# Macaron block (FFN, linear causal attention, FFN): the planes of two of three normalisations turned by DMA instead of TensorE

### What does this kernel compute?

```
def ffn(x, wr, wi, bias):            # w sparse, but held dense
    y = real(ifft(fft(x) @ complex(wr, wi)))
    return y + bias
def attn(h, wq):                     # 16 heads of 64, causal, no softmax
    q = h @ wq ; k = v = h
    return tril(q @ k.T) @ v
x = x + 0.5 * ffn(layernorm(x), wr, wi, bias)
x = x + attn(layernorm(x), wq)
x = x + 0.5 * ffn(layernorm(x), wr, wi, bias)
```

### Which lines change?

For the first and third normalisation (k = 1 and 3) ScalarE and VectorE make U and V from nA in token layout, side by side in a tile tk of 128 x 2048 float16; two such tiles take turns. One DMA transpose on SyncE's queue (sy_turn) moves a whole tk tile into one of three pT buffers with the features on the partitions. The 64 turns of these tiles on TensorE are gone, and so are the waits on ps_T for them; the second normalisation keeps its turns on TensorE. The order on VectorE and ScalarE is moved: rounds of both next tiles stand together ahead of the query copies, the norm of tile b stands behind the first FFN's addition, and in the prologue the planes of tiles 0 and 1 are made as soon as their norm is there.

```diff
--- before.py
+++ after.py
-        m_t = {k: sem("m_t%d" % k) for k in (1, 2, 3)}
+        m_t2 = sem("m_t2")
+        m_dt = [sem("m_dt%d" % i) for i in range(3)]
...
-        E0(nc.sbuf_tensor("pad1", [128, 4096], F32))
+        tk = [E0(nc.sbuf_tensor("tk%d" % j, [128, 2048], F16)) for j in range(2)]
+        E0(nc.sbuf_tensor("pad1", [128, 2048], F32))
...
-        pU = [E0(nc.sbuf_tensor("pU%d" % j, [128, 1024], F16)) for j in range(2)]
-        E0(nc.sbuf_tensor("pad3", [128, 1024], F32))
-        pV = [E0(nc.sbuf_tensor("pV%d" % j, [128, 1024], F16)) for j in range(2)]
+        pT = [E0(nc.sbuf_tensor("pT%d" % j, [128, 2048], F16)) for j in range(3)]
         sbias = E0(nc.sbuf_tensor("sbias", [128, 1024], F32))
-
-        pU.append(E0(nc.sbuf_tensor("pU2", [128, 1024], F16)))
-        pV.append(E0(nc.sbuf_tensor("pV2", [128, 1024], F16)))
...
+        def sy_turn(sy, k, g):
+            i = RPOS[k, g]
+            if i >= 3:
+                kk, gg = RING[i - 3]
+                sy.wait_ge(m_f[kk], gg + 1)
+            sy.wait_ge(m_pu[k], g + 1)
+            sy.wait_ge(m_pv[k], g + 1)
+            sy.dma_start_transpose(pT[i % 3][:, :].rearrange("p (f q) -> p f q", q=128),
+                                   tk[g % 2][:, :]).then_inc(m_dt[i % 3], 16)
...
+            sy_turn(sy, 1, 0)
+            sy_turn(sy, 1, 1)
...
-            for g in range(NG):
-                sy.wait_ge(m_e[3], g + 1)
-                sy.dma_start(d_out[128 * g:128 * (g + 1), :], R[g % NSLOT][:, :]
-                             ).then_inc(m_do[g % NSLOT], 16)
-                if g + NSLOT < NG:
-                    sy.wait_ge(m_do[g % NSLOT], 16 * (g // NSLOT + 1))
-                    sy_load(sy, g + NSLOT)
+            for P in range(NP + 1):
+                a, b, a1, a2, b2 = 2 * P - 2, 2 * P - 1, 2 * P, 2 * P + 2, 2 * P + 3
+                if P:
+                    sy_turn(sy, 3, b)
+                    for g in (a, b):
+                        sy.wait_ge(m_e[3], g + 1)
+                        sy.dma_start(d_out[128 * g:128 * (g + 1), :], R[g % NSLOT][:, :]
+                                     ).then_inc(m_do[g % NSLOT], 16)
+                if P < NP - 1:
+                    sy_turn(sy, 1, a2)
+                    sy_turn(sy, 1, b2)
+                if P:
+                    for g in (a, b):
+                        if g + NSLOT < NG:
+                            sy.wait_ge(m_do[g % NSLOT], 16 * (g // NSLOT + 1))
+                            sy_load(sy, g + NSLOT)
+                if P < NP:
+                    sy_turn(sy, 3, a1)
...
-        def pe_transpose(pe, k, g, src):
-            pe.wait_ge(m_n[k], g + 1)
+        def pe_transpose(pe, g, src):
+            pe.wait_ge(m_n[2], g + 1)
             for i in range(8):
                 last = pe.matmul(ps_T[:, 128 * i:128 * (i + 1)], src[:, 128 * i:128 * (i + 1)],
                                  sid[:, :], is_transpose=True,
                                  start=(i % 4 == 0), stop=(i % 4 == 3))
-            last.then_inc(m_t[k], 1)
-
-        def pe_t_read(pe, k, g):
-
-            pe.wait_ge(m_pu[k], g + 1)
-            pe.wait_ge(m_pv[k], g + 1)
-            if k == 2:
-                pe.wait_ge(m_k, g + 1)
+            last.then_inc(m_t2, 1)
+
+        def pe_t_read(pe, g):
+
+            pe.wait_ge(m_pu[2], g + 1)
+            pe.wait_ge(m_pv[2], g + 1)
+            pe.wait_ge(m_k, g + 1)
 
         def pe_ffn(pe, k, g, a):
-            u, v = pU[RPOS[k, g] % 3], pV[RPOS[k, g] % 3]
-            pe.wait_ge(m_pu[k], g + 1)
+            i = RPOS[k, g]
+            u, v = pT[i % 3][:, 0:1024], pT[i % 3][:, 1024:2048]
+            pe.wait_ge(m_dt[i % 3], 16 * (i // 3 + 1))
             for kb in range(8):
                 for h in range(2):
                     pe.matmul(ps_A[a][:, 512 * h:512 * (h + 1)], u[:, 128 * kb:128 * (kb + 1)],
                               wMX[:, 1024 * kb + 512 * h:1024 * kb + 512 * (h + 1)],
                               start=(kb == 0), stop=False)
-            pe.wait_ge(m_pv[k], g + 1)
             for kb in range(8):
                 for h in range(2):
                     last = pe.matmul(ps_A[a][:, 512 * h:512 * (h + 1)],
@@ -473,10 +492,6 @@
             pe.wait_ge(m_qq, 8)
             pe.matmul(ps_A[0][:, 0:8], s_ones[:, :], gq[:, 8:16], start=True,
                       stop=True).then_inc(m_nm, 1)
-            pe_transpose(pe, 1, 0, nA[0])
-            pe_t_read(pe, 1, 0)
-            pe_transpose(pe, 1, 1, nA[1])
-
             pe.wait_ge(m_nv, 2)
             pe.wait_ge(m_vt, 8)
             pe.wait_ge(m_mx, 8)
@@ -487,37 +502,26 @@
                     if P:
                         pe.wait_ge(m_ma, 2 * a1)
                     pe_ffn(pe, 1, a1, 0)
-                if P:
-                    pe_t_read(pe, 3, a)
-                    pe_transpose(pe, 3, a + 1, nA[1])
                 if P < NP:
                     if P:
                         pe.wait_ge(m_e[2], a1)
                     pe_ffn(pe, 1, a1 + 1, 1)
-                    if P:
-                        pe_t_read(pe, 3, a + 1)
-                    else:
-                        pe_t_read(pe, 1, 1)
-                    pe_transpose(pe, 2, a1, n2[0])
-                if P:
-
+                    pe_transpose(pe, a1, n2[0])
+                if P:
                     if P < NP:
                         pe.wait_ge(m_e[1], a1 + 1)
                     else:
                         pe.wait_ge(m_ma, 2 * a1)
                     pe_ffn(pe, 3, a, 0)
                 if P < NP:
-                    pe_t_read(pe, 2, a1)
-                    pe_transpose(pe, 2, a1 + 1, n2[1])
+                    pe_t_read(pe, a1)
+                    pe_transpose(pe, a1 + 1, n2[1])
                 if P:
                     if P < NP:
                         pe.wait_ge(m_e[1], a1 + 2)
                     else:
                         pe.wait_ge(m_e[2], a1)
                     pe_ffn(pe, 3, a + 1, 1)
-                if P < NP - 1:
-                    pe_t_read(pe, 2, a1 + 1)
-                    pe_transpose(pe, 1, a2, nA[0])
                 if P < NP:
                     if P == 0:
                         pe.wait_ge(m_qx, 8)
@@ -528,30 +532,20 @@
                     else:
                         pe.wait_ge(m_e[1], 1)
                     pe_query(pe, P, 0)
-                if P < NP - 1:
-                    pe_t_read(pe, 1, a2)
-                    pe_transpose(pe, 1, a2 + 1, nA[1])
-                if P < NP:
                     if P:
                         pe.wait_ge(m_e[3], a + 2)
                     else:
                         pe.wait_ge(m_e[1], 2)
                     pe_query(pe, P, 1)
-                    if P < NP - 1:
-                        pe_t_read(pe, 1, a2 + 1)
-                    else:
-                        pe_t_read(pe, 2, a1 + 1)
+                    pe_t_read(pe, a1 + 1)
                     pe_attention(pe, a1)
-
                     pe.wait_ge(m_ma, 2 * a1 + 2)
                     pe_attention(pe, a1 + 1)
-                    pe.wait_ge(m_ma, 2 * a1 + 3)
-                    pe_transpose(pe, 3, a1, nA[0])
 
 
         def sc_round(se, k, g):
-            se.wait_ge(m_t[k], g + 1)
             if k == 2:
+                se.wait_ge(m_t2, g + 1)
                 t3 = ps_T[:, :].rearrange("p (f q) -> p f q", q=128)
                 u3 = qU[:, :].rearrange("p (f q) -> p f q", q=256)
                 k3 = sK[:, :].rearrange("p (f q) -> p f q", q=256)
@@ -570,11 +564,14 @@
                 se.wait_ge(m_pv[2], g + 1)
                 se.activation(k3[:, :, q0:q0 + 128], t3, AF.Copy).then_inc(m_k, 1)
                 return
-            i = RPOS[k, g]
-            if i >= 3:
-                kk, gg = RING[i - 3]
-                se.wait_ge(m_f[kk], gg + 1)
-            se.activation(pU[i % 3][:, :], ps_T[:, :], AF.Copy,
+            i = RING.index((k, g))
+            before = [n for n in range(i) if RING[n][1] % 2 == g % 2]
+            if before:
+
+                n = before[-1]
+                se.wait_ge(m_dt[n % 3], 16 * (n // 3 + 1))
+            se.wait_ge(m_n[k], g + 1)
+            se.activation(tk[g % 2][:, 0:1024], nA[g % 2][:, :], AF.Copy,
                           scale=1.0 / SPH).then_inc(m_pu[k], 1)
 
...
+            sc_round(se, 1, 0)
+            sc_round(se, 1, 1)
             se.wait_ge(m_dq[0], 64)
...
-            sc_round(se, 1, 0)
-            sc_round(se, 1, 1)
...
                     sc_round(se, 1, a2)
+                    sc_round(se, 1, a2 + 1)
                 if P < NP:
                     sc_query(se, P, 0)
                     sc_query(se, P, 1)
-                if P < NP - 1:
-                    sc_round(se, 1, a2 + 1)
-                if P < NP:
                     sc_query(se, P, 2)
...
-            i = RPOS[k, g] % 3
-            ve.scalar_tensor_tensor(pV[i][:, :], pU[i][:, :], 1.0 - SPH,
-                                    ps_T[:, :], op0=ALU.mult,
+            t = tk[g % 2]
```

(28 more changed lines are left out.)

### What did one profiled run look like?

One profiled execution on the slowest core, in us unless ns is written; L12 is line 12 of the kernel. 1 busy time (PEld: TensorE's weight loads), 2 busy tenths in 40 slices (PEclk: granted clock), 3 DMA queues, 4 the chain that ended last, 5 costly groups with the idle time before them and its releaser, 6 DMA issues.

```text
span 1205.3 us, 21740 instructions; the slowest of 8 cores (1201.7 to 1205.3 us)
## 1 busy us (share of the span) xinstructions
PE 1106.3 (92%) x8660; PEld 807.0 (67%) x8660; DVE 650.8 (54%) x743; ACT 271.2 (23%) x333; POOL 243.2 (20%) x277
## 2 busy tenths in 40 slices
PE   0578669999999999999999999999999999999996
PEld 0457257685948586776858595867677685859593
DVE  4967845546373636455564637363645546463523
ACT  2354421212212221212112221212121211222210
POOL 0000422213130312222221303031222222130201
PEclk9989769999999999999999999999999999999998
DMA  6623400201102020202010110202020201000000
GB/s 209 179 70 93 135 1 2 70 1 36 36 9 63 2 71 1 71 1 71 2 54 19 25 47 1 71 1 71 1 71 2 70 2 53 19 35 2 18 19 35
DMA packets 14833, 52.37 MB, mean 43 GB/s; under 512 B 1552, under 2 KB 1808, under 8 KB 14736
## 3 DMA queue, kind: packets, MB, share of 16 engines
q1 hardware_dynamic: 14736, 50.99, 13.5%
HBM read 34.21 MB, written 16.78 MB: 42 GB/s over the span
## 4 chain that ended last, share of the span: by engine, by line
PE 69%; DVE 15%; issue 8%; ACT 3%; POOL 3%; DMA 1%; DVEq 0%; POOLq 0%; ACTq 0%; SPq 0%
PE ps_A L356 10%; PE ps_A L425 10%; PE ps_A L362 10%; PE ps_A L373 9%; PE ps_A L378 9%; PE ps_T L339 5%; PE ps_A L405 5%; DVE bnst L699 5%; DVE R L732 3%; PE ps_T L394 3%; PE ps_S L413 3%; PE ps_A L394 2%; POOL rstd L292 2%; DVE qV L719 1%; ACT sK L571 1%
## 5 line engine op out<-in xcount | busy, mean ns | idle before, releaser
L356 PE MATMUL ps_A<-wMX,pU 128*128 128x512 f16 x1024 | 235.6, 384 | 0.0
L362 PE MATMUL ps_A<-wMY,pV 128*128 128x512 f16 x1024 | 232.8, 381 | 0.0
L289 POOL TENSOR_SCALAR rstd<-mv 128x1 f32<-128x1 f32 x96 | 29.2, 304 | 838.9 <-DVE mv L702 838.9
L362 PEld LDWEIGHTS ps_A<-wMY,pV 128*128 128x128 f16 x1024 | 100.5, 98 | 121.7 <-issue 4.0
L356 PEld LDWEIGHTS ps_A<-wMX,pU 128*128 128x128 f16 x1024 | 101.4, 99 | 110.0 <-issue 6.2
L297 POOL TENSOR_TENSOR R<-R,sbias 128x1024 f32<-128x1024 f32 x64 | 151.4, 2367 | 45.0 <-DVE nA L708 44.7
L724 DVE SCALAR_TENSOR_TENSOR pV<-pU,ps_T 128x1024 f16<-128x1024 f16 x64 | 77.4, 1209 | 137.2 <-ACT pU L577 137.2
L732 DVE SCALAR_TENSOR_TENSOR R<-ps_A,scal,R 128x1024 f32<-128x1024 f32 x64 | 81.9, 1280 | 111.5 <-PE ps_A L362 111.5
L373 PE MATMUL ps_A<-qU,wQX 128*128 128x256 f16 x1024 | 133.6, 274 | 0.0
L378 PE MATMUL ps_A<-qV,wQY 128*128 128x256 f16 x1024 | 133.3, 273 | 0.0
L699 DVE BATCH_NORM_STATS2 bnst<-R 128x6 f32<-128x512 f32 x192 | 122.8, 681 | 5.0
(11 more groups left out here) (84 smaller groups left out, 1003.1 us busy)
## 6 DMA issues: line engine op xcount, KB each, us to landing
R<-x SPq DMA_DIRECT2D x32, 512.0 KB, 4.5
out<-R SPq DMA_DIRECT2D x32, 512.0 KB, 2.7
wqA<-wq SPq DMA_DIRECT2D x8, 512.0 KB, 7.6
tst<-tab SPq DMA_DIRECT2D x2, 1024.0 KB, 9.1
wst<-wra SPq DMA_DIRECT2D x4, 512.0 KB, 8.0
wst<-wrb SPq DMA_DIRECT2D x4, 512.0 KB, 9.6
wst<-wia SPq DMA_DIRECT2D x4, 512.0 KB, 10.6
wst<-wib SPq DMA_DIRECT2D x4, 512.0 KB, 11.6
```

The lines of the kernel that those rows point to most:

```text
L356: pe.matmul(ps_A[a][:, 512 * h:512 * (h + 1)], u[:, 128 * kb:128 * (kb + 1)], wMX[:, 1024 * kb + 512 * h:1024 * kb + 512 * (h + 1)], start ...
L362: last = pe.matmul(ps_A[a][:, 512 * h:512 * (h + 1)], v[:, 128 * kb:128 * (kb + 1)], wMY[:, 1024 * kb + 512 * h:1024 * kb + 512 * (h + 1)] ...
```

### How long did it take before?

| | |
|---|---|
| median of 3 runs | 1207.33 us (1206.41 to 1207.51) |
| profiled execution | 1206.82 us, span of its slowest core 1205.3 us |
| TensorE busy (PE) | 1106.3 us, 92% |
| TensorE weight loads (PEld) | 807.0 us, 67% |
| VectorE (DVE) | 650.8 us, 54% |
| ScalarE (ACT) | 271.2 us, 23% |
| GpSimd (POOL) | 243.2 us, 20% |
| bias add R<-R,sbias on GpSimd | 64 times, mean 2367 ns |
| remainder V of the FFN planes on VectorE, source ps_T (pV) | 64 times, mean 1209 ns |
| U of the FFN planes on ScalarE, source ps_T (pU) | 64 times, mean 1023 ns |
| granted TensorE clock, share of full speed | 0.977 to 0.980 |
| DMA | 52.37 MB, mean 43 GB/s |

### What was expected?

The prediction took TensorE to bound the kernel, almost without a gap in a steady pair of tiles: 1207.3 - 52 - 16 + 5 + 3 + 3 = 1150 us, range 1135 to 1225.

### Faster or slower?

Faster: a run takes 4.2% less time than it did.

The changed kernel takes 1155.17 us (median of 8 runs, 1154.41 to 1156.01) against 1206.77 us for the kernel before in the same comparison: ratio 0.9575, interval 0.9564 to 0.9585. The forecast was 1150 us, range 1135 to 1225. The profiled execution of the changed kernel has a span of 1153.6 us on the slowest core.

A forecast was written before the change was run, and what follows sets the result against it.

The forecast's parts named there:

- 60 turns on the path: TensorE's stream in the rounds: of 64 turns taken out, 60 counted on the path at 0.87 us each, 52 us gained.
- The wait on sK: Turn ahead of the query product no longer waits for ScalarE's copy to sK: 16 of 19.2 us gained.
- The new wait at the second norm: Tile b's norm and remainder ahead of the second normalisation on VectorE: 0.3 us of wait a pair, 5 us lost.
- Start: Kernel start: waiting for norm planes delays the weights some 3 us, two turns before the first product fall away; about level.
- End: Kernel end: the latency of the last turns is open there, 3 us lost.
- contention: An allowance for contention, with no place named: 3 us lost.
- The hidden latency: Third normalisation, tile b: ready at about 540, wanted by its product at about 550, so up to 10 us are hidden.
- the losing case: If a transpose takes 20 us, each of 16 pairs waits some 10 us: 1310 us; chance of slower 0.22.

### Why was the prediction right?

**The main cause.** The time fell by 51.6 us (1206.8 to 1155.2) because TensorE, which is busy 92% of the span and almost without a gap in the rounds, no longer does 64 turns of 0.87 us. With 62 unread turns put back at their old places and nothing else changed, the kernel took 1194.1 us: 39 us of the gain were gone. That is less than 60 x 0.87 = 52 us because one of the four turns in each round fills a gap that the changed kernel has (below). With that gap removed in both, the turns cost 1194.0 - 1142.7 = 51.3 us. Two smaller effects nearly cancel: a wait that is gone (12.7 us between the kernel with the turns put back and the kernel before) and a gap that is new (12.5 us).

**60 turns on the path, 52 us: right.** The forecast counted turns, not busy time, and priced one by the distance from its start to the start of the product behind it (0.87 us) instead of its own duration (1.04 us). 64 x 1.04 would have been 67 us; the runs of the previous paragraph give 51.3.

**The wait on sK, 16 us: right in kind, some 2 to 4 us too large.** The turn ahead of the query product wrote the PSUM buffer ps_T and so waited for ScalarE's copy from it to sK. In the kernel after, that gap is gone; the query product follows the last FFN product after 3.45 us. Put back by itself, on top of the turns, this wait made the stretch between the first and the last round's scores 11.9 us longer (973.7 against 961.9 us). The whole kernel took 1214.1 us with it, more than the kernel before, but four of its cores had a granted clock of 0.968 to 0.969; the 11.9 us stand on the trace of the others, with 0.976 to 0.979 and 1202.1 to 1207.8 us. The kernel before has 976.3 us for that stretch; the other 2.5 us lie in the same gap, which is 0.98 us in its rounds and 0.80 us in that run, and what makes this difference is open. The forecast read 19.2 us of idle time in 15 waits from the profile before, as 1.28 us a pair. One of the 15 was 7.5 us, in the first round; the others were 11.7 us in 14. A row of "us in all, times" is not a mean per round.

**The new wait at the second norm, 5 us: the step that was mis-sized.** The forecast saw the place (norm and remainder of tile b ahead of the second norm on VectorE, 2.2 us to spare, GpSimd's add in front of rstd) and put 0.3 us a round on it. It is 0.83 us in 15 rounds. With GpSimd's bias add moved behind that norm, and no other change, the kernel took 1142.7 us, 12.5 us less. The size had been read from a row in which the remainder runs alone: 1.20 us. Beside the add it takes 2.16 us, and the norm comes 0.95 us later. GpSimd's first rstd operation grows too, from 0.22 to 1.20 us, but it ends with the remainder whether the add is near or not (0.98 us with the add moved), so this part is not the add's doing. In the kernel before, the remainder read its second operand from PSUM; it now has both in SBUF, as GpSimd's add has. The one remainder of the kernel before that ran beside a bias add (for 1.0 us, start 131.03) took 1.22 us, no more than alone. The Trainium skill, "SBUF — State Buffer", section "Who interferes with whom", says that a VectorE instruction with two SBUF inputs contends with a GpSimd instruction that reads SBUF, and this case's trace agrees: 2.16 against 1.20 us, and a mean over all 64 of 1462 against 1209 ns before. The add came to stand beside the remainder when the change moved the norm of tile b behind the first FFN's addition: the add begins when that norm is done, and in the kernel before it was over 3.2 us ahead of the remainder. No run undoes that move alone. The forecast also missed that the removed turn had itself been the slack: with the turns back the same move of the add was worth 0.1 us.

**Start, level: right.** The first FFN product starts 2.8 us later (132.41 against 129.60 us), near the 3 us that the forecast gave for making the two tiles' planes ahead of the weights; no run isolates this. The first scores come at 184.73 against 184.28 us: the first round no longer has its 7.5 us wait on sK and its turns, but it has new waits of 1.6 and 2.8 us, and one of 6.0 in place of 4.3 us.

**End, +3 us, and contention, +3 us: neither came.** From the last round's first scores to the end the kernel takes 1153.6 - 1108.63 = 45.0 us against 1205.3 - 1160.53 = 44.8. TensorE waits 7.9 us there for a transpose, but two turns and a wait of 4.7 us for the norm are gone. Issuing every transpose twice cost 3.6 us in all, in the last round for the most part (a wait of 10.4 in place of 7.9 us), and left a round at 61.7 us, so in the rounds the added traffic cost TensorE nothing that can be seen.

**The hidden latency, up to 10 us: right, and the losing case (20 us a transpose) did not come.** A 512 KB transpose occupies SyncE's queue for 2.05 us and lands 4.4 us after its issue (medians), like the plain transfers (2.7 to 4.5 us). Tile b's transpose is issued at 521.66 and its product starts at 532.13, so 10.5 us were there for some 4.4. A rule says the same: the Trainium skill, "Advanced Engine Details and Errata", section "X-Bar Transpose (TRN2)", holds that transpose DMAs are as fast as regular ones. For the time to landing the trace agrees. For the engines' share it does not: the 64 transposes took the share of the 16 DMA engines' time from 13.5% of 1205.3 us to 29.7% of 1153.6 us. As an estimate, with the plain transfers taken to cost the same in both kernels, that is 180 us for 33.6 MB or 187 GB/s, where the 51.0 MB of plain transfers had 313 GB/s. With twice the transposes the rounds stayed as they were, so this cost no time in them.

**The sum.** Between the first and the last round's scores the gain was 976.3 - 923.9 = 52.4 us. By the runs it is made of 50.7 us for the turns (961.9 - 911.1, both with the bias add moved) and 11.9 us for the wait on sK, minus 12.8 us for the new gap; the 2.5 us that remain lie in the wait on sK, as said. Start and end together lost 0.7 us. The forecast of a 57 us gain had 52 + 16 - 5 - 3 - 3. The turns were right, the sK wait was 2 to 4 us too large and the new gap 7.5 us too small. The 6 us for end and contention, of which less than 1 us came, hid about half of these two errors; that part of the closeness is luck.

### What carries over to other kernels?

Where TensorE has no gaps, price what is taken out by the distance between the starts of its neighbours, and ask whether the removed piece was the slack of another chain: here a gap of 0.83 us a round opened, and moving one GpSimd instruction closed it (1155.2 to 1142.7 us). A DMA transpose of 512 KB can replace eight 128x128 TensorE turns a plane pair if its 4.4 us can hide behind other work (tile b's had 10.5 us); here only the last round paid. When an operation's operand moves from PSUM to SBUF, look at what GpSimd does at that moment.

### What did the runs show of the hardware?

- A DMA transpose of 128 x 2048 float16 took 1.77 us of SyncE's queue at least, 2.05 us in the median and 4.46 us at most, and landed 4.3, 4.4 and 7.7 us after its issue. It moved in pieces: (134672 - 1552) / 64 = 2080 packets under 512 B each, about 252 B a packet.
- A VectorE operation with both operands in SBUF took 2.16 us beside a GpSimd add and 1.20 us without; with one operand in PSUM it took 1.22 us beside the add. A GpSimd operation on 128x1 that began while such a remainder ran ended with it, and took 1.20 or 0.98 us in place of 0.22 us.
- The norm on VectorE, which reads one 128x1024 tile in SBUF, took 2.75 us beside the bias add and 0.81 us without, in the kernel before (2.76 against 0.81 us after). There it stood ahead of the copy to sK for which the late turn waited.
- TensorE's turns and products ran at the same pace (0.87 us a turn and 3.45 us a stage of 16 matmuls, granted clock 1.00 over the rounds) with none, 64 or 128 DMA transposes beside them; with the turns put back TensorE was busy for 962 of 962 us of the rounds at the full 2.4 GHz.
